# Absorbed query weights in half-array tiles of 64 weight columns

**Profiler page.** The page is one execution under the profiler, slowest core; times in us unless marked ns, Lnnn a source line. Parts: engine busy times, 40 slices in busy tenths (PEclk is TensorE's granted clock), DMA queues, the critical chain, the costliest instruction groups (busy, mean ns, idle before and its releaser), DMA issues.

```text
span 148.3 us, 3478 instructions; the slowest of 8 cores (147.2 to 148.3 us)
## 1 busy us (share of the span) xinstructions
PE 139.5 (94%) x1230; PEld 117.0 (79%) x1230; DVE 116.7 (79%) x285; ACT 97.5 (66%) x246; POOL 82.4 (56%) x85
## 2 busy tenths in 40 slices
PE   5979887999799999999999999999999999999991
PEld 2569875998689898898998889887888877677791
DVE  0454599999897989799998897778696699579952
ACT  4154854659999999996988575667574467547200
POOL 4000494483727600899920089566886969499930
PEclk9999999999999999999999999999999999999999
DMA  3999999999999991000029602809662808660002
GB/s 132 185 315 298 325 324 259 382 313 285 283 301 336 321 201 38 2 4 0 7 80 274 219 0 71 283 4 256 168 188 99 278 9 241 168 232 4 0 0 71
DMA packets 6385, 25.78 MB, mean 174 GB/s; under 512 B 736, under 2 KB 1248, under 8 KB 4832
## 3 DMA queue, kind: packets, MB, share of 16 engines
q1 hardware_dynamic: 6368, 25.56, 57.6%
HBM read 25.30 MB, written 0.26 MB: 172 GB/s over the span
## 4 chain that ended last, share of the span: by engine, by line
PE 80%; DVE 6%; DMA 4%; ACT 4%; issue 3%; SPq 1%; DVEq 0%
PE ps_t L562 10%; PE ps_y L452 5%; PE ps_gap L501 5%; PE ps_long L452 5%; PE ps_long L454 4%; PE ps_y L454 4%; PE ps_long L453 4%; PE ps_y L453 4%; DMA wv<-x 4%; PE ps_long L598 4%; PE ps_pv L582 3%; PE ps_pv L586 3%; PE ps_pv L583 3%; PE ps_pv L516 3%; PE ps_gap L509 2%
## 5 line engine op out<-in xcount | busy, mean ns | idle before, releaser
L1131 POOL TENSOR_TENSOR wo_lo<-wo_raw,wo_hi 128x512 fp32r<-128x512 f32 x11 | 15.1, 1384 | 12.3 <-DVE wo_hi L931 12.3
L905 DVE TENSOR_TENSOR pt_lo_long<-ps_t,pt_hi_long 128x512 f16<-128x512 f32 (+3 forms) x32 | 17.3, 584 | 5.5 <-ACT pt_hi_long L759 5.4
L890 DVE CUSTOM_DVE_ANT_0 sm_long<-ps_long,causal 128x1024 f32<-128x1024 f32 (+3 forms) x16 | 16.2, 1016 | 1.6 <-PE ps_long L454 1.0
L748 ACT ACTIVATE p_long<-sm_long,row_min 128x1024 f32<-128x1024 f32 (+3 forms) x16 | 16.0, 999 | 1.5 <-DVE row_min L890 1.5
L759 ACT CAST pt_hi_long<-ps_t 128x512 f16<-128x512 f32 (+3 forms) x32 | 14.6, 508 | 2.6 <-PE ps_t L562 2.6
L1111 POOL TENSOR_TENSOR b_lo<-pack,b_hi 128x256 fp32r<-128x256 f32 x8 | 6.2, 780 | 17.8 <-ACT b_hi L722 17.4
L767 ACT ACTIVATE o_row<-ps_pv,row_rcp 128x64 f32<-128x64 f32 x32 | 10.3, 321 | 8.7 <-PE ps_pv L586 7.4
L562 PE MATMUL ps_t<-ident,p_long 128*128 128x128 f32 x104 | 14.3, 275 | 0.0
L452 PE MATMUL ps_long<-k_hi,q_hi 128*128 128x512 f32 (+2 forms) x32 | 12.5, 392 | 0.0
L562 PEld LDWEIGHTS ps_t<-ident,p_long 128*128 128x128 f32 x104 | 11.7, 141 | 0.6 <-DVE pt_lo_short L905 0.2
L454 PE MATMUL ps_long<-k_hi,q_lo 128*128 128x512 f32 (+2 forms) x32 | 11.2, 351 | 0.0
(11 more groups left out here) (276 smaller groups left out, 461.1 us busy)
## 6 DMA issues: line engine op xcount, KB each, us to landing
wo_raw<-wo_t SPq DMA_DIRECT2D x8, 1024.0 KB, 6.5
pack<-q_pack SPq DMA_DIRECT2D x8, 768.0 KB, 10.8
wv<-x SPq DMA_DIRECT2D x4, 256.0 KB, 5.0
wo_raw<-x SPq DMA_DIRECT2D x4, 256.0 KB, 8.7
x_t<-x_cols SPq DMA_DIRECT2D x4, 256.0 KB, 9.5
wo_raw<-w_scale SPq DMA_DIRECT2D x1, 1024.0 KB, 8.8
wo_raw<-w_zero SPq DMA_DIRECT2D x1, 1024.0 KB, 11.4
x_t<-w_int SPq DMA_DIRECT2D x1, 1024.0 KB, 10.8
```

The lines of the kernel that those rows point to most:

```text
L748: act.activation(probs[:, 0:width], masked[:, 0:width], ACT.Exp, scale=-1.0, bias=row_min[:, u:u + 1], accum_out=row_sum[:, u:u + 1]).then ...
L890: dve.tensor_tensor_reduce(masked[:, 0:width], ps[:, start:start + width], causal[:, S - width:S], -SCALE, -MASKED, ALU.add, ALU.min, row_ ...
L905: dve.tensor_tensor(lo[:, cols], ps_t[k % 2][:, 0:width], hi[:, cols], ALU.subtract).then_inc(pt_done, 1)
L1131: pool.tensor_tensor(w_lo, w, f32(w_hi), ALU.subtract).then_inc(wo_done, 1)
```

**Starting point.**

- time, median of 3 runs: 149.87 us (149.59 to 150.63)
- profiled execution: time, span of its slowest core: 150.05 us, 148.3 us
- spans of the eight cores: 147.2 to 148.3 us
- TensorE matmul (PE) busy: 139.5 us, 94%, 1230 instructions
- TensorE weight loads (PEld) busy: 117.0 us, 79%
- VectorE, ScalarE, GpSimd busy: 116.7 us, 97.5 us, 82.4 us
- chain that ended last: PE 80%, DVE 6%, DMA 4%, ACT 4%, issue 3%

**Task.**

```python
q = (_rms_norm(x @ wq_a.T, q_norm_w) @ wq_b.T).reshape(b, s, NH, 192)      # 192 query latents
q_nope, q_pe = q[..., :128], q[..., 128:]
kv_up = (_rms_norm(kv_c, kv_norm_w) @ wkv_b.T).reshape(b, s, NH, 256)      # 64 key latents
k_nope, v = kv_up[..., :128], kv_up[..., 128:]
scores = (einsum('bshd,bthd->bhst', q_nope, k_nope) + einsum('bshd,btd->bhst', q_pe, k_pe)) * scale
out = einsum('bhst,bthd->bshd', softmax(causal(scores)), v) @ wo.T
return x + out * silu(ffn(x))
```

**Patch.** Each main matmul of a head becomes two, with 64 weight columns each: the first writes output partitions 0 to 63 (left half of the array), the second 64 to 127 (right half). The tails get one matmul for each head, 64 weight columns against the 64 key weights of that head alone; heads 0 and 2 write the lower partitions, heads 1 and 3 the upper, so left and right alternate here as well. Two tails that lie in different partitions share the same PSUM columns, and `tail_products` reads them there. A quad has 12 matmuls in place of 6. Nothing is moved in any engine's order, and what ScalarE and VectorE read has the same sizes.

```diff
     def tail_products(src, odd):
 
-        at = src[odd * QT:(odd + 1) * QT, QUAD * KL:2 * QUAD * KL]
-        return at.rearrange("p (q o c) -> p q o c", q=QUAD // PAIR, o=PAIR)[:, :, odd, :]
+        at = src[odd * QT:(odd + 1) * QT, QUAD * KL:(QUAD + QUAD // PAIR) * KL]
+        return at.rearrange("p (q c) -> p q c", q=QUAD // PAIR)
...
             for h in range(QUAD):
                 keys = slice(h * KL, (h + 1) * KL)
-                pe.matmul(dst[:, keys], main[:, h * P:(h + 1) * P], wk[:, keys], start=True, stop=True)
-            for pair in range(QUAD // PAIR):
-
-                both = slice(pair * PAIR * KL, (pair + 1) * PAIR * KL)
-                mm = pe.matmul(dst[:, QUAD * KL + pair * P:QUAD * KL + (pair + 1) * P], tail[:, both], wk[:, both],
-                               start=True, stop=True)
+                for rows in (slice(0, QT), slice(QT, P)):
+
+                    cols = slice(h * P + rows.start, h * P + rows.stop)
+                    pe.matmul(dst[rows, keys], main[:, cols], wk[:, keys], start=True, stop=True)
+            for h in range(QUAD):
+
+                rows, keys = slice(h % PAIR * QT, (h % PAIR + 1) * QT), slice(h * KL, (h + 1) * KL)
+                at = QUAD * KL + h // PAIR * KL
+                mm = pe.matmul(dst[rows, at:at + KL], tail[:, h * QT:(h + 1) * QT], wk[:, keys], start=True, stop=True)
             mm.then_inc(qw_ready, 1)
```

**Estimate beforehand.** TensorE was taken to bound the kernel (94% busy, 80% of the chain). Eight quads saving 0.5 us each give 4 us, about 2.2 reaching the end, lowered to 1.6 for possible serial loads: 148.3 us, range 146.7 to 150.2.

**Outcome.** Faster: a run takes 0.5% less time than it did.

| | before | with the change |
|---|---|---|
| time, median of 11 runs each | 149.98 us (149.59 to 150.71) | 149.24 us (148.83 to 149.88) |
| ratio | | 0.995, 95% interval 0.9927 to 0.9973 |
| profiled execution: time, span of its slowest core | 150.05 us, 148.3 us | 149.88 us, 148.1 us |
| span, median of the eight cores | 147.7 us | 146.7 us |

The change makes the kernel faster by 0.5%, 0.74 us; 1.6 us had been forecast. The profiled execution of after has one slow core of 148.1 us, whose first loads came late, so its page stands 0.2 us from the page before. The other seven cores lie between 146.1 and 147.1 us. In some executions cores of one die ran at a lower clock and up to 18 us longer; all times, spans and ratios in this text are of the others.

What follows compares the result with a forecast made beforehand.

Steps and rivals of the forecast that it cites:

- the pace: Quad's weight loads: half-width load holds its half array about 0.055 us; 24 passes near 0.7 us side by side, 1.3 serially.
- the cost of the half mode: At each quad's edges: going into and out of half mode charged 0.1 us each, with no row for it.
- the saving of a quad: Each of eight quads on TensorE: 0.5 us saved if halves work side by side, 4 us in all.
- what share reaches the end: Chain holds quads at 15.5, 28.6, 43.5, 52.3 and 60.2 us; about 2.2 us of 4 would reach the end.
- the fifth quad: Quad between 34.7 and 40.4 us: not among the five quads the forecast listed on the chain.
- The first three quads: Of these the forecast's chain held one, at 15.5 us; early quads were said to be followed by VectorE and ScalarE waits.
- The discount from 2.2 to 1.6 us: End saving: about 2.2 us lowered to a likeliest 1.6 for some chance that half-width loads run serially.
- The rival of a slower kernel: Quads: serial half loads and two array drains lose 0.2 us each, 1.6 in all, 151.5 us; slower by over 1%: 0.08.

**Why the prediction was wrong.**

The prediction said that TensorE bounds the kernel, that half-array passes would save it 0.5 us in each of eight quads, that about 2.2 us of these 4 would reach the end, and, with a discount for the case that half-width loads run one after another, 148.3 us, 1.6 less. Measured were 149.24 us against 149.98, and, on another occasion, 149.09 against 149.98: 0.7 to 0.9 us.

- **The main cause of what was measured.** The passes of the left and the right half run side by side, so TensorE gets faster, but sequences through ScalarE and VectorE are hardly behind it in the stage in which they stand, and they take half of the gain. A quad takes 0.85 us instead of 1.34 to 1.42. Of 1.89 us that TensorE gains in the last five quads, 0.98 is lost before 70 us, nearly all of it in waits for VectorE or ScalarE, and 0.91 us reaches the end. With a part of the masking, exponentials and casts of ScalarE and VectorE left out, 1.56 us did. With the same products in another order, all left ones first, a quad took 1.12 us and the kernel's time didn't differ from before (ratio 0.9984, 0.996 to 1.0008); its median core ended 0.4 us earlier, where with turns it is 1.0.
- **Right: the pace.** The load of 128 f32 columns had set 0.112 us a pass, for 64 and for 128 moving columns alike. I forecast 0.7 us of passes for a quad if the halves work together; the trace shows 24 passes, 0.031 us apart on average, 0.70 us from the first start to the last. The Trainium skill, "TensorEngine Tiling (Array Packing)", section "Tiling Modes", states that different tiles can execute weight loads and matmuls in parallel; the trace agrees, with load records of 137 ns on two column halves at 0.031 us a pass.
- **Right: the cost of the half mode, by an estimate without a row.** I charged 0.1 us for going in and 0.1 for going out. The traces show 0.09 us ahead of the quad at 28 us (0.53 for 0.44 us) and 0.10 behind it (0.91 for 0.81 us), and less behind the last three quads. The same section of the Trainium skill says that a change of the tiling mode drains the engine; the trace agrees in that the products on both sides are delayed, by up to 0.2 us a quad together.
- **A little too high: the saving of a quad.** With its edges it is 0.30 to 0.45 us, 0.38 on average, and not 0.5.
- **The step that failed: what share reaches the end.** I took the page's chain, 80% TensorE, and five quads on it (the first, the fourth and the last three), and let nearly all of their saving through, 2.2 us. The first brought nothing: the lead is 0.24 us ahead of it and behind it. The other four saved 1.52 us and 0.91 stayed. The chain is the path of the kernel as it was. It doesn't say how far behind the next path lies. Other rows would have: from 44 to 66 us TensorE was busy for 22.00 of 22.00 us, but ScalarE for 21.59 and VectorE for 19.68, and the weight loads had short waits for VectorE (at 56.1 us) and ScalarE (at 64.7 us) already, which the longer matmul records cover. After the change these waits grew by 0.15 and 0.44 us. With that part left out in both kernels, so that ScalarE was busy for 18.8 and VectorE for 17.3 us of the stretch, the change gave 1.64 us on the median core, against 1.0 us at full work, and the last two quads kept all of their 0.9 us.
- **Right: the fifth quad was left out of the sum.** Between 34.7 and 40.4 us the chain before went through ScalarE and VectorE alone, and TensorE waited 1.1 us for VectorE there already. The quad in it saved 0.37 us in the engine, and the wait became 1.4.
- **The first three quads.** With the change in the last five quads only, the kernel took 149.56 us beside 150.30 of the kernel before, and the median core's span fell by 1.0 us, as with all eight. I had counted one of the three.
- **Luck.** The discount from 2.2 to 1.6 us was made for loads that follow each other, which did not come. It brought the number nearer for another reason than the one that holds.
- **The rival of a slower kernel did not come.** It needed loads of the halves that follow each other; these loads run together.
- **Open.** ScalarE and VectorE take turns in holding the lead: with only ScalarE's mask conversions shortened, the wait of 63.5 us went, waits for VectorE at 65.6 and 67.8 us took its place, and the median core gained 0.1 us. How the loss divides between the two engines wasn't measured further, nor what delays three passes behind the quad at 43 us by 0.14 us.

**What to carry to other kernels.**

Before a saving on the bounding engine is let through to the end, look in that stretch at the busy time of all engines and at the waits of the weight loads. A TensorE that is busy for 22.00 of 22.00 us can have short waits under its matmul records, and each of them names the engine whose path lies right behind; here 0.91 of 1.89 us came through. Lightening one of two such engines was not enough here. If plain f32 products have short moving operands, the weight load sets their pace, and two column halves by turns hide it, here 24 passes in 0.85 us for 12 in 1.34 to 1.42. They should alternate in program order (grouped by half the same products took 1.12 us), and each such group costs 0.1 to 0.2 us at its edges, so that it should be long.

**What the runs showed of the hardware.**

- Two column halves of the array load and multiply side by side in plain f32. Each half starts a pass every 0.058 us, and with turns the engine starts one every 0.031 us on average; a full-array pass with 128 weight columns and the same 64 moving columns takes 0.112 us.
- The halves don't keep the program's order between them. With all left products ahead of all right ones, the first tail product starts at 28.57 us, while main products of the right half, earlier in the program, start until 28.74.
- A group of half-array products delays what stands ahead of it by 0.09 to 0.10 us and what stands behind it by 0.02 to 0.11 us here.
